# Moving three second-layer biases out of TensorE: one to VectorE ahead of the tanh, two into the gathered remainder

**Profiler page.** How to read it: one execution, slowest core, us unless ns; L and a number is a source line. 1 busy time by engine, 2 the same in 40 slices (tenths; PEclk the granted TensorE clock), 3 DMA queues, 4 the chain that set the end, 5 groups by cost and what they waited for, 6 DMA issues and landing times.

```text
span 169.8 us, 2702 instructions; the slowest of 8 cores (168.2 to 169.8 us)
## 1 busy us (share of the span) xinstructions
PE 162.4 (96%) x1043; PEld 147.0 (87%) x1043; DVE 117.9 (69%) x155; ACT 99.5 (59%) x123; POOL 24.8 (15%) x21
## 2 busy tenths in 40 slices
PE   6968999999998999999999999999999999999983
PEld 5848999998886889999998888899999988888982
DVE  4263758379659947846664999884965289999721
ACT  3253657459583564556549878755342498778430
POOL 2500574000310403325503000000000000000000
PEclk9999999999999999999999999999999999999998
DMA  4989999999999997653568799999998564996000
GB/s 31 292 239 263 298 274 319 363 295 326 353 256 315 334 339 236 219 162 121 221 127 267 180 345 383 318 333 331 340 304 263 170 221 165 330 276 240 0 0 0
DMA packets 12867, 41.81 MB, mean 246 GB/s; under 512 B 2591, under 2 KB 2719, under 8 KB 12854
## 3 DMA queue, kind: packets, MB, share of 16 engines
q1 hardware_dynamic: 10550, 37.44, 68.1%
q0 software_dynamic: 2304, 4.20, 10.4%
HBM read 45.82 MB, written 0.00 MB: 270 GB/s over the span
## 4 chain that ended last, share of the span: by engine, by line
PE 66%; DMA 22%; DVE 4%; DVEq 2%; issue 2%; ACT 1%; SPq 1%; POOLq 0%
DMA wraw<-units 17%; PE acc_ps L471 11%; PE acc_ps L473 11%; PE acc_ps L472 11%; PE acc_ps L391 9%; PE acc_ps L390 9%; PE acc_ps L389 9%; PE fill_ps L353 5%; DMA rows<-tables,lists 4%; DVE wsp L675 3%; DVEq L802 2%; ACT wsp L489 1%; DMA num_sb<-numbers 1%; SPq L280 1%; PE acc_ps L465 1%
## 5 line engine op out<-in xcount | busy, mean ns | idle before, releaser
L675 DVE TENSOR_TENSOR wsp<-wraw,wsp 128x1024 fp32r<-128x1024 f32 x69 | 83.1, 1223 | 33.0 <-ACT wsp L489 29.2
L489 ACT ACTIVATE wsp<-wraw 128x1024 fp32r<-128x1024 f32 x69 | 72.7, 1061 | 42.8 <-PE acc_ps L391 18.2
L389 PE MATMUL acc_ps<-X,wsp 128*128 128x256 f32 x188 | 54.0, 287 | 0.0
L391 PE MATMUL acc_ps<-X,wsp 128*128 128x256 f32 x188 | 53.2, 283 | 0.0
L390 PE MATMUL acc_ps<-X,wsp 128*128 128x256 f32 x188 | 53.2, 283 | 0.0
L471 PE MATMUL acc_ps<-wsp,X 128*128 128x512 f32 (+1 forms) x114 | 43.4, 381 | 0.0
L473 PE MATMUL acc_ps<-wsp,X 128*128 128x512 f32 (+1 forms) x114 | 42.5, 373 | 0.0
L472 PE MATMUL acc_ps<-wsp,X 128*128 128x512 f32 (+1 forms) x114 | 42.5, 373 | 0.0
L389 PEld LDWEIGHTS acc_ps<-X,wsp 128*128 128x128 f32 x188 | 36.0, 192 | 0.1
L390 PEld LDWEIGHTS acc_ps<-X,wsp 128*128 128x128 f32 x188 | 36.0, 192 | 0.1
L391 PEld LDWEIGHTS acc_ps<-X,wsp 128*128 128x128 f32 x188 | 36.0, 191 | 0.0
(11 more groups left out here) (76 smaller groups left out, 62.7 us busy)
## 6 DMA issues: line engine op xcount, KB each, us to landing
wraw<-units SPq DMA_DIRECT2D x69, 512.0 KB, 8.3
late<-late_bias SPq DMA_DIRECT2D x1, 640.0 KB, 16.8
pair<-dense SPq DMA_DIRECT2D x1, 324.0 KB
staged<-bias_rows SPq DMA_DIRECT2D x1, 141.1 KB
rows<-tables,lists POOLq DMA_INDIRECT x8, 12.0
rem<-tables,lists POOLq DMA_INDIRECT x8, 6.6
ident<-ident_in SPq DMA_DIRECT2D x1, 72.0 KB
num_sb<-numbers SPq DMA_DIRECT2D x1, 48.0 KB, 1.9
```

The lines of the kernel that those rows point to most:

```text
L389: pe.matmul(out, w[:, 0, :], x[:, :, 0, :], start=first, stop=False)
L391: mm = pe.matmul(out, w[:, 1, :], x[:, :, 0, :], start=False, stop=last)
L489: act.activation(wsp[:, u % SPLIT, 0, :], wraw[:, u % RAW, :], ACT.Copy).then_inc(w_hi, 1)
L675: dve.tensor_tensor(wsp[:, u % SPLIT, 1, :], wraw[:, u % RAW, :], wsp[:, u % SPLIT, 0, :].bitcast(f32), ALU.subtract).then_inc(w_split, 1)
```

**Starting point.**

| | us |
|---|---|
| measured, median of 3 (171.54 to 173.07) | 171.68 |
| the profiled execution | 171.57 |
| its span, slowest core | 169.8 |
| TensorE (PE) busy | 162.4 (96%) |
| VectorE (DVE) busy | 117.9 (69%) |
| ScalarE (ACT) busy | 99.5 (59%) |
| GpSimd (POOL) busy | 24.8 (15%) |

**Computes.**

```python
t = tanh(relu(x_not @ Wn1 + bn1) @ Wn2 + bn2)      # 2 "not" fields of 8
iv = field_vectors.at[:, not_idx].set(t)           # 8 fields x 1024
def pair_fuse(pairs, W1, b1, W2, b2):
    v = concatenate([iv[:, pairs[:, 0]], iv[:, pairs[:, 1]]], axis=-1)
    return relu(v @ W1 + b1) @ W2 + b2
sum_res = pair_fuse(and_pairs, Wa1, ba1, Wa2, ba2).sum(1) \
        + pair_fuse(or_pairs, Wo1, bo1, Wo2, bo2).sum(1) + remaining @ iv
z = sum_res / count        # then a dense tower: 1040 -> 512 -> 256 -> 1
```

**Modification.** The stacked bias operand `bias_sp` and its six matmuls (two results in each half of n2, one in each half of z) go. n2's bias arrives as a broadcast to 128 partitions. VectorE adds it as it reads the bank into `rows`, and ScalarE's tanh then works on `rows` in place; before, ScalarE read the bank. ba2 (twice) and bo2 (once) become two more rows of the tables, and GpSimd gathers them into `rem` ahead of the eight remaining terms, each gather waiting for the one before; the first overwrites, so the memset of `rem` goes.

```diff
-BIAS_ROW = {"n2": 0, "z": 2}
+Z_BIASES = ANDS + ORS
+N_BIAS = F + F + SLOTS + SLOTS * F + SLOTS
+NUMBERS = N_BIAS + Z_BIASES
 def read_by_act(stage):
-    return STAGES[stage][0] in TURNED + ("n2", "t1")
+    return STAGES[stage][0] in TURNED + ("t1",)
@@ sync
                 if u == 3:
-                    sp.dma_start(bias_raw, bias_rows).then_inc(bias_in, 16)
+                    sp.dma_start(n2_bias[:, :], n2_bias_in.to_broadcast([P, H])).then_inc(bias_in, 16)
@@ gpsimd
-            pool.memset(rem[:, :], 0.0).then_inc(cleared, 1)
...
             for s in range(NOTS, SLOTS):
                 gather(rows[:, s, :], tables, L_PAIR + s - NOTS, row_in[s])
+            for b in range(Z_BIASES):
+                if b:
+                    pool.wait_ge(rem_in, 16 * b)
+                gather_rows(rem[:, :], tables, num_sb[:, N_BIAS + b:N_BIAS + b + 1], rem_in, ALU.add if b else ALU.bypass)
             pool.wait_ge(lists_ready, 3)
             pool.wait_ge(w_hi, UNPAIRED_FROM + 1)
-            pool.wait_ge(cleared, 1)
             for f in range(F):
-                if f:
-                    pool.wait_ge(rem_in, 16 * f)
+                pool.wait_ge(rem_in, 16 * (Z_BIASES + f))
                 gather(rem[:, :], tables, L_REST + f, rem_in, ALU.add)
@@ tensor
-                if name in BIAS_ROW:
-                    for r in range(SUMS[i]):
-                        add_bias(bank(i, r)[:, :], BIAS_ROW[name] + c)
-                    begun = [True] * SUMS[i]
@@ scalar, turn_nots
-                act.wait_ge(unit_done, u + 1)
-                act.activation(nots[:, r, c * COLS:(c + 1) * COLS], bank(i, r)[:, :], ACT.Tanh).then_inc(act_read, 1)
+                wait_read(act, i, r)
+                half = nots[:, r, c * COLS:(c + 1) * COLS]
+                act.activation(half, half, ACT.Tanh).then_inc(nots_turned, 1)
@@ vector, read_result
                 dve.wait_ge(unit_done, u + 1)
+                if name == "n2":
+                    dve.wait_ge(bias_in, 16)
+                    dve.tensor_tensor(nots[:, r, half], bank(i, r)[:, :], n2_bias[:, half], ALU.add).then_inc(dve_read, 1)
+                    return
@@ vector, place
-                        wait_read(dve, STAGE_NO["n2", c], NOTS - 1)
+                        dve.wait_ge(nots_turned, NOTS * (c + 1))
@@ vector, main loop (ahead of the weight splits of unit u)
                 for i, r in WHOLE.get(u, ()):
-                    if STAGES[i][0] in ("o1", "z"):
+                    if STAGES[i][0] in ("n2", "o1", "z"):
                         read_result(u, i, r)
```

More of the change, by code:

```diff
@@ L70 @@
 AT = {(name, c): FIRST_UNIT[i] for i, (name, c, _) in enumerate(STAGES)}
-BIAS_ROW = {"n2": 0, "z": 2}
-BIASES = 4
-BIAS_AT = 1
 LATE_BIAS = {"o1": 0}
@@ L81 @@
 WARM_UPS = 28
[L82 to L85, removed]
 DIN = DC + 1
@@ L89 @@
 D_ONES, D_W, D_BIAS, DCOLS = P, 2 * P, 2 * P + T1, 2 * P + T1 + T2
-NUMBERS = F + F + SLOTS + SLOTS * F + SLOTS
+Z_BIASES = ANDS + ORS
+N_BIAS = F + F + SLOTS + SLOTS * F + SLOTS
+NUMBERS = N_BIAS + Z_BIASES
 Fill = namedtuple("Fill", "unit part kind slot k0 stage result blocks", defaults=(0, 0, FB))
@@ L177, in turned_for, with tower @@
     return None
-def tower(nc, tables, units, bias_rows, late_bias, dense, numbers, ident_in, y_dram):
+def tower(nc, tables, units, n2_bias_in, late_bias, dense, numbers, ident_in, y_dram):
     f32, f32r, i32 = mybir.dt.float32, mybir.dt.float32r, mybir.dt.int32
@@ L197, in tower @@
         pair = sb("pair", [P, ANDS, COLS])
-        bias_sp = sb("bias_sp", [BSTACK, COLS + PICK], f32r)
+        n2_bias = sb("n2_bias", [P, H])
         late = sb("late", [P, LATE_COLS])
@@ L218, in tower @@
         y_rows = sb("y_rows", [P, Y_TILE])
-        bias_raw = staged[0:BSTACK, :, :].rearrange("p a b -> p (a b)")[:, 0:COLS + BIASES]
         zeros = X[:, X_WARM, :, :, :].rearrange("p a b c -> p (a b c)")
@@ L237, in tower @@
         lists_ready, counted = sem("lists_ready"), sem("counted")
-        cleared = sem("cleared")
         row_in = [sem(f"row_in{s}") for s in range(SLOTS)]
         rem_in, rem_steps = sem("rem_in"), sem("rem_steps")
-        pick_ready, bias_hi, bias_split = sem("pick_ready"), sem("bias_hi"), sem("bias_split")
+        nots_turned = sem("nots_turned")
         dense_hi, dense_split = sem("dense_hi"), sem("dense_split")
@@ L307, in gather, with gather_rows @@
             def gather(dst, table, lst, where, op=ALU.bypass):
+                gather_rows(dst, table, lists[:, lst:lst + 1], where, op)
+            def gather_rows(dst, table, which, where, op):
                 pool.indirect_dma_start(
                     out=dst, out_offset=None, in_=table,
-                    in_offset=bass.IndirectOffsetOnAxis(ap=lists[:, lst:lst + 1], axis=0),
+                    in_offset=bass.IndirectOffsetOnAxis(ap=which, axis=0),
                     bounds_check=table.shape[0] - 1, oob_is_err=False, compute_op=op).then_inc(where, 16)
-            pool.memset(rem[:, :], 0.0).then_inc(cleared, 1)
             pool.wait_ge(lists_ready, 1)
@@ L354, in fill @@
                 t.then_inc(fill_done, 1)
-            def add_bias(ps, row):
-                pe.wait_ge(bias_split, 1)
-                pe.matmul(ps, bias_sp[:, COLS + row * P:COLS + (row + 1) * P], bias_sp[:, 0:COLS], start=True, stop=False)
             def warm_up(ps, times):
@@ L515, in read_turned @@
                 else:
-                    act.wait_ge(bias_split, 1)
                     kept = staged[:, 2 * c + r, :]
@@ L559, in _ @@
                     split_w(later)
-                if u == BIAS_AT:
-                    act.wait_ge(bias_in, 16)
-                    act.activation(bias_sp[:, 0:COLS], bias_raw[:, 0:COLS], ACT.Copy).then_inc(bias_hi, 1)
                 for i, r in WHOLE.get(u, ()):
@@ L601, in _ @@
             f_no = num_sb[:, 2 * F + SLOTS:2 * F + SLOTS + SLOTS * F].rearrange("p (s f) -> p s f", f=F)
-            slot_no = num_sb[:, 2 * F + SLOTS + SLOTS * F:]
+            slot_no = num_sb[:, 2 * F + SLOTS + SLOTS * F:N_BIAS]
             def slot_rows():
@@ L618, in slot_rows @@
                 dve.tensor_copy(lists[:, L_NOT:L_PAIR], slot_row[:, 0:NOTS]).then_inc(lists_ready, 1)
[L620 to L629, removed]
             def pair_rows():
@@ L735, in add_nots_left @@
             def add_nots_left():
-                dve.wait_ge(rem_in, 16 * F)
+                dve.wait_ge(rem_in, 16 * (Z_BIASES + F))
                 dve.wait_ge(counted, 1)
@@ L797, in _ @@
                     count_terms()
-                if u == BIAS_AT:
-                    split_bias()
                 if u == SOURCES_AT:
@@ L831 @@
            a["W_top2"].reshape(1, T1 // P, P, T2).transpose(0, 2, 1, 3).reshape(1, P, UCOL)])
-    vectors = np.concatenate([a["L0_rec_b" + s].reshape(2, COLS) for s in ("n2", "a2", "o2")])
     late_bias = np.concatenate([a["L0_rec_bo1"], a["W_top3"].reshape(-1)]).reshape(1, LATE_COLS)
-    pick = np.zeros((BIAS_IN, BIASES), np.float32)
-    z = BIAS_ROW["z"]
-    for r in range(z):
-        pick[r, r] = 1
-    for c in range(2):
-        pick[z + c, z + c], pick[z + 2 + c, z + c] = ANDS, ORS
-    bias_rows = np.zeros((BSTACK, COLS + BIASES), np.float32)
-    for p0 in (0, BLO):
-        bias_rows[p0:p0 + BIAS_IN] = np.concatenate([vectors, pick], axis=1)
     numbers = np.concatenate(
         [np.cumsum([0] + VOCAB[:-1])] + [a["L0_rec_" + s].reshape(-1) for s in ("not_idx", "and_pairs", "or_pairs")]
-        + [np.tile(np.arange(F), SLOTS), np.arange(SLOTS)])
+        + [np.tile(np.arange(F), SLOTS), np.arange(SLOTS)]
+        + [sum(VOCAB) + np.repeat(np.arange(2), (ANDS, ORS))])
     numbers = np.tile(numbers.astype(np.int32), (P, 1))
@@ L855 @@
     same = {
-        "tables": np.concatenate([a[f"tbl_{f}"] for f in range(F)]), "units": units, "bias_rows": bias_rows,
-        "late_bias": late_bias, "ident_in": ident_in,
+        "tables": np.concatenate([a[f"tbl_{f}"] for f in range(F)] + [a["L0_rec_ba2"].reshape(1, H), a["L0_rec_bo2"].reshape(1, H)]), "units": units,
+        "n2_bias_in": a["L0_rec_bn2"].reshape(1, H), "late_bias": late_bias, "ident_in": ident_in,
     }
@@ L874 @@
     args = [nc.dram_tensor(name, feeds[0][name].shape, mybir.dt.from_np(feeds[0][name].dtype), kind="ExternalInput").ap()
-            for name in ("tables", "units", "bias_rows", "late_bias", "dense", "numbers", "ident_in")]
+            for name in ("tables", "units", "n2_bias_in", "late_bias", "dense", "numbers", "ident_in")]
     y = nc.dram_tensor("y", (P, 1), mybir.dt.float32, kind="ExternalOutput").ap()
```

**Predicted.** The prediction took TensorE to bound the kernel from 53.7 us on. It summed 171.7 + 3.1 (handover) + 2.5 (added traffic) - 0.5 (z's two matmuls) = 176.8 us, with a range of 174.0 to 179.6 us.

**Outcome.** Slower: a run takes 5.0% more time than it did.

The kernel with the change takes 181.02 us (median of 10 runs, 180.45 to 183.45) against 172.35 us for the kernel before in the same runs. The ratio is 1.0505, with a 95% interval of 1.0456 to 1.0554: 5% slower, about 8.7 us. The forecast's range ended at 179.6 us. Some executions of any of these kernels come out longer than the rest, the longest of them with a lower granted clock on one die; the ratios and intervals leave them out, and so do the times of the experiments unless it is said otherwise.

A forecast was written before the change was run, and what follows sets the result against it.

The forecast's parts named there:

- bound by TensorE from the first transpose of a placed row: From 53.7 us the chain of waits hardly leaves TensorE; that transpose's start and TensorE's work after it count.
- only the two bias matmuls of z: Of six removed matmuls, four stand ahead of 53.7 us where TensorE waits anyway; z's two count: -0.5 us.
- The handover: VectorE's bias add between its third and fourth split delays tanh, weight splits and placing: +3.1 us on the chain.
- The delay of the awaited weight by added traffic: Broadcast and gathers in the saturated stretch delay the weight the chain waits for by 2 to 4 us; 2.5 taken.
- one gather and part of a second: From about 28 us, these, together with the broadcast, delay the awaited weight, at 2.2 us for each gather.
- the sum: Whole kernel: 171.7 + 3.1 (handover) + 2.5 (added traffic) - 0.5 (z's matmuls) = 176.8 us.
- The later gathers run off the chain: Gathers after the first and part of the second were said to add nothing to the chain.
- priced the bias gathers as bytes: Three gathers of 0.5 MB priced at the gather queue's cost, 10.4% of the span for 4.2 MB: 2.2 us each.

The follow-up runs named there:

- n2 half alone: Against the kernel before: VectorE adds n2's bias from a broadcast, four bias matmuls go, z keeps its matmuls, no bias gathers; 179.9 us, ratio 1.0449.
- z alone: Against the kernel before: z's biases gathered into the remainder, its two bias matmuls gone, n2 as before; 183.3 us profiled, 184.9 us in a second execution.

**Why the direction was right and the size too small.**

The main cause of the loss is the new handover of the second not layer. Before, ScalarE read the bank through the tanh while VectorE was busy with weight splits. Now VectorE adds the bias first, between its third and fourth split, ScalarE's tanh and its next weight split wait for that, and VectorE's fourth split and the placing of rows wait for those. From the start of the weight split that the chain hangs on to the placing it took 9.7 us before and 13.0 us after, on the slowest core of each. TensorE waits for the placed rows for 3.8 to 5.5 us, and comes out of the wait at half its clock. With the bias gathers left out, the kernel took 179.3 us (ratio to before 1.0412); with the old handover on top of that (and n2's bias not added) it took 174.3 us (1.0096). So the handover with the clock that hangs on it is worth 3.2% of the 5.05%.

Point by point:

- That the kernel is bound by TensorE from the first transpose of a placed row (53.7 us) on, and that only the start of that transpose and what follows it count, was right. It started at 60.7 us on the slowest core, 7.0 us later, and the span grew by 8.9 us.
- That only the two bias matmuls of z give anything, 0.5 us, held: from the first transpose of a placed row to the last instruction each of the eight cores took 116.0 us before; with all six gone, and TensorE's clock held up by zeros in its wait (bias gathers left out), they took 115.5 to 115.8 us. The four of n2 bought nothing that shows: with all six gone, the bias gathers left out and the old handover kept, the kernel was still 1.0% slower than before.
- The handover was forecast at 3.1 us and measured at 3.3 us. The order of the queues gave it: the adds, the tanh, a split of ScalarE, a split of VectorE, one behind the other (the first tanh runs beside the second add).
- The delay of the awaited weight by added traffic was put at 2.5 us. On the slowest core it was 3.7 us, in the mean of the eight cores 2.6 (45.0 against 42.4 us). The mean was well guessed; the time is that of the slowest core. Its makeup was wrong too: one gather and part of a second were to carry most of it, but only 1.1 us of the mean goes away with the three gathers; the other 1.5 us stays without them, when the bias broadcast to 128 partitions is the one transfer added. With the n2 half alone, which makes both bias loads and no bias gather, the mean was 45.5 us; with the bias gathers alone it was 42.5 us. No run takes the broadcast alone away, so its share stays open.
- The step that failed is the sum, 171.7 + 3.1 + 2.5 - 0.5: it had no term for TensorE's clock, and its term for the late load was 1.2 us too small for the slowest core (2.5 against 3.7). The wait that the longer handover makes was counted at its length alone. In the trace of the changed kernel, TensorE is idle for 3.8 us on the slowest core, comes back at a granted clock of 0.50 (1.2 GHz) and stays there until 66.1 us: four transposes in 1.08 us instead of 0.63, the next four in 0.85 instead of 0.44, eight matmuls at 0.43 instead of 0.23, together about 2.4 us. With the clock held up by 14 matmuls of zeros in that wait (bias gathers left out) the kernel took 177.2 us against 179.3 us, ratios of 1.0256 and 1.0412; the intervals overlap, but the rows of two cores whose first transpose starts within 0.03 us show the spans 2.6 us apart. The time from the first transpose to the last instruction says the same on every core: 117.0 to 118.2 us with the change, 115.5 to 115.8 us where the zeros held the clock, so 1.5 to 2.7 us for the clock. The Trainium skill, page "TensorE: Matmul & The Clock Gate", section "What's actually happening", says that the gate's resting state is the half rate and that activity releases it; this trace agrees, with 0.50 behind the wait here and 1.00 at the same place before the change, where the wait was 0.6 us.
- "The later gathers run off the chain" held for the profiled run, but only just. The last gather was issued at 115 to 123 us instead of 88 to 96, and VectorE waited for it on seven cores. With the gathers alone changed, and n2 left as it was, the kernel took 183.3 and 184.9 us: VectorE waited 16.4 us for the eleventh gather and TensorE 8.8 us for the weight split behind it. The forecast had priced the bias gathers as bytes, where they were links of a serial chain of 11 to 20 us each. Their bytes were underpriced too: 2.9 us of all 16 DMA engines for each, not 2.2.

By rows of the slowest core: +3.7 (load) + 3.3 (handover) + 2.4 (clock) - 0.5 (two matmuls) = 8.9 us, the growth of the span. By runs: 3.2% handover with its clock, of which about 1.6% clock; 0.9% gathers, not clear of noise; 1.0% what is left. What makes up that rest, the broadcast's load or something else, no run shows.

The Trainium skill, page "DMA: Bandwidth & Descriptors", section "Issuing engines are not separate DMA queues", says that transfers started by GpSimd and by SyncE run on the same 16 engines and interleave. This case agrees: with the three gathers (started by GpSimd) left out, the split of the awaited weight (loaded by SyncE) starts at 43.9 instead of 45.0 us in the mean.

**What to carry to other kernels.**

Before an elementwise step moves to another engine, write down that engine's list and see between which entries it lands; two adds of 0.6 us each cost 3.3 us here, because two engines that worked side by side now took turns. When a forecast says that TensorE will wait some microseconds more in the middle of a dense stretch, add what it may lose at half clock afterwards: 2.4 us on the slowest core here for a wait of 3.8. In the profiles of the whole change, of the same without bias gathers and of the n2 half alone, each of the 21 cores that waited 3.3 to 5.5 us for the placed rows lost 1.3 to 2.7 us after it, measured from the first transpose to the last instruction against cores that kept their clock; where the wait was 0.6 to 2.1 us, one core of ten lost that much (1.7 us). A transfer in a chain of dependent gathers cost its latency at that place and moment, not only its bytes, and slack behind such a chain can vanish when another part of the kernel gets faster.

**What was not expected.**

- The three bias gathers took 20, 12 and 11 us to land, while the chained gathers of the terms after them took 2 to 9 us beyond their issue. All 128 partitions of a bias gather read one and the same row, on all eight cores; whether that makes them slow, or only the busy DMA engines at that time, was not tried and stays open.
- The two halves of the change don't add up: z alone 183 us or more, n2 alone 179.9 us, both 181.0 us. The lateness that the n2 half makes hides part of the late end of the gathers that the z half makes; the other part is that the gathers' chain ended some 4 us sooner with both halves, which stays unexplained.
- The cores spread more: spans of 168.2 to 169.8 us before, of 174.2 to 178.7 us after. On the slowest core a weight load came so late that TensorE had waited 3.2 us already at the start of n2, and its clock was down to 0.50 there too, from 46 to 48 us.
